# A mixture-of-experts macaron layer on one core: the start of a stage placed inside the stage in front, and gathers with a pause after each pair

**Profile.** The page is one execution under the profiler, slowest core; times in us unless marked ns, Lnnn a source line. Parts: engine busy times, 40 slices in busy tenths (PEclk is TensorE's granted clock), DMA queues, the critical chain, the costliest instruction groups (busy, mean ns, idle before and its releaser), DMA issues.

```text
span 1985.5 us, 35564 instructions
## 1 busy us (share of the span) xinstructions
PE 1483.1 (75%) x11274; PEld 1248.2 (63%) x11275; DVE 1046.6 (53%) x3253; ACT 617.9 (31%) x1254; POOL 836.3 (42%) x1060
## 2 busy tenths in 40 slices
PE   4797787999966878578676877699665547799760
PEld 4796686988854558446564557598544326688550
DVE  4666556644434655557645567244346547384332
ACT  2333223444432323223222323144222112244220
POOL 4553585565532200130083003756333442755646
PEclk9897898999986988779787898799767777899885
DMA  3722323556552112220232012255422443346555
GB/s 117 228 86 78 93 80 108 167 167 158 164 143 59 39 54 86 80 59 23 74 115 69 25 36 84 84 162 161 132 64 74 137 128 105 100 146 163 154 166 177
DMA packets 175218, 215.71 MB, mean 109 GB/s; under 512 B 18800, under 2 KB 156144, under 8 KB 175088
## 3 DMA queue, kind: packets, MB, share of 16 engines
q0 software_dynamic: 28416, 77.63, 14.9%
q1 hardware_dynamic: 100976, 92.32, 14.4%
q10 hardware_dynamic: 45696, 44.05, 6.8%
HBM read 119.56 MB, written 94.37 MB: 108 GB/s over the span
## 4 chain that ended last, share of the span: by engine, by line
PE 54%; DVE 16%; issue 11%; POOL 6%; another core or an unknown queue 6%; ACT 5%; DMA 1%; ACTq 0%; DVEq 0%; POOLq 0%; SPq 0%
PE bank L1468 8%; PE bank L1479 7%; PE bank L1618 7%; PE bank L1480 6%; PE bank L1481 6%; PE bank L1539 4%; POOL queries_high L763 2%; DVE bn_stats L1066 2%; DVE score_maxima L1352 2%; PE bank L1870 2%; PE bank L1813 2%; ACT raw_weights L907 1%; PE bank L1697 1%; DVE score_maxima L1409 1%
## 5 line engine op out<-in xcount | busy, mean ns | idle before, releaser
L746 POOL DMA_INDIRECT rows_and_results<-normalised_by_token,rows_of_slots x336 | 319.3, 950 | 223.2 <-PE bank L1468 134.7
L689 POOL DMA_INDIRECT gathered_results<-slot_results,slot x128 | 121.7, 951 | 389.8 <-DVE combined_rows L1302 282.0
L1250 DVE TENSOR_TENSOR rows_transposed_low<-bank,rows_transposed_high 128x512 fp32r<-128x512 f32 x168 | 116.0, 691 | 268.2 <-ACT rows_transposed_high L836 173.5
L1479 PE MATMUL bank<-expert_gate_up_high,rows_transposed_high 128*128 x672 | 211.3, 314 | 32.4 <-DVE rows_transposed_low L1250 17.4
L761 POOL TENSOR_SCALAR keys_high<-iota,place_in_page_of_choice 128x128 fp32r<-128x128 f32 x96 | 58.0, 604 | 339.6 <-DVE place_in_page_of_choice L1189 332.2
L1480 PE MATMUL bank<-expert_gate_up_low,rows_transposed_high 128*128 x672 | 194.7, 290 | 2.6 <-issue 2.6
L1481 PE MATMUL bank<-expert_gate_up_high,rows_transposed_low 128*128 x672 | 193.5, 288 | 0.0
L1618 PE MATMUL bank<-expert_down,hidden_work 128*128 x672 | 185.3, 400 | 2.6 <-issue 2.0
L1479 PEld LDWEIGHTS bank<-expert_gate_up_high,rows_transposed_high 128*128 128x128 f32 x672 | 132.6, 197 | 46.8 <-issue 45.2
L1479 PE MATMUL bank<-rows_transposed_high,shared_gate_up_high 128*128 128x256 f32 x512 | 160.1, 313 | 0.3 <-DVE hidden_work L1025 0.3
L1480 PE MATMUL bank<-rows_transposed_low,shared_gate_up_high 128*128 128x256 f32 x512 | 153.7, 300 | 0.0
(11 more groups left out here) (275 smaller groups left out, 3694.0 us busy)
## 6 DMA issues: line engine op xcount, KB each, us to landing
slot_results<-rows_and_results ACTq DMA_DIRECT2D x168, 256.0 KB
partial_sums<-rows_and_results SPq DMA_DIRECT2D x96, 256.0 KB, 2.1
rows_and_results<-partial_sums SPq DMA_DIRECT2D x72, 256.0 KB, 3.1
normalised_by_token<-normalised_rows SPq DMA_DIRECT2D x64, 256.0 KB, 2.5
rows_and_results<-in_L_attn_hidden_states SPq DMA_DIRECT2D x32, 256.0 KB, 3.2
normalised_rows<-partial_sums SPq DMA_DIRECT2D x24, 256.0 KB
out<-normalised_rows SPq DMA_DIRECT2D x24, 256.0 KB
rows_and_results<-normalised_by_token,rows_of_slots POOLq DMA_INDIRECT x336
```

The costliest lines, as they stand in the source:

```text
L689: gp.indirect_dma_start(into[:, t, k, :], None, ys[part], bass.IndirectOffsetOnAxis(ap=slot[:, b, k, 2 * i + t:2 * i + t + 1], axis=0))\
L746: gp.indirect_dma_start(rows[:, i % NS, t, :], None, norm_d, bass.IndirectOffsetOnAxis(ap=listed[:, page:page + 1], axis=0))\
L1250: dve.tensor_tensor(flat(xt_l[:, k]), bank[k][:], flat(xt_h[:, k]).bitcast(F32), ALU.subtract)\
L1479: pe.matmul(out_, lh, rh, start=first, stop=False)
```

**Timings so far.**

| | us |
|---|---|
| median of 3 runs (lowest, highest) | 1988.15 (1980.69, 1991.82) |
| the profiled execution, own time | 1987.23 |
| its span, first to last instruction | 1985.5 |
| PE busy | 1483.1 (75%) |
| PEld (weight loads, beside PE) busy | 1248.2 (63%) |
| DVE busy | 1046.6 (53%) |
| POOL busy | 836.3 (42%) |
| ACT busy | 617.9 (31%) |
| mean granted clock of PE, 1.00 is full speed | 0.848 |

**Computes.**

```
x = x + 0.5 * ffn(layernorm(x))
x = x + attention(layernorm(x))
x = x + 0.5 * ffn(layernorm(x))

ffn:  top 2 of 16 experts by (x @ router.T + bias), weights = softmax of the two scores
      out = weighted sum of the two experts' down(silu(gate(x)) * up(x)), plus a shared expert (256 hidden)
attention, 16 heads of 16, for each batch:
      comp = (relu(x[:256] @ W1 + b1) @ W2 + b2), mean over groups of 4 -> 64 rows
      rows 0..255    causal self-attention among themselves
      rows 256..2047 cross-attention to the 64 rows of comp
```

**Change tried.** Four edits.

1. **Chained** token stages (T0_1, T0_2, T0_3): PE, DVE and ACT have no fence between them. The next stage's statistics of blocks 0 to 3, its norms, `apply` of 0 and 1, `turn(0)` and high and low of 0 stand in the last steps of the stage in front. Norm groups are (0,1), (2,3), (4..7) in place of (0,1), (2..7). The routing chunks stand at steps 0, 2, 3, 4, 5 of the host (T0_3: two at step 3). About half of the 32 `invert` products and `list_slots` move to steps 1 to 3 of the stage after the host. `ranks` writes to `bank[1]` in place of `bank[5]`.
2. **Joined** token stages (T1_0, T1_1, T1_2, each behind an A stage without last sums): statistics, norms and turns of the first blocks and `gate_up(0)` stand in the last step of the A stage; `output(6)` writes to `bank[1]`. The fence stays, after them.
3. A0, A1, A2, A3 are **opened** by the stage in front (E0, T1_0, T1_1, E1a): POOL gathers their pairs 0 and 1 ahead of that stage's builds (in an E stage ahead of its end), SP loads their rows, and `attention_head` (combine 0, norm 0, combine 1 on DVE), `attention_apply(0)` on ACT and `rows_turned(0)` on PE stand in the last steps.
4. **Pauses**: in the A stages POOL waits after each pair's four gathers until that pair has landed, `last_pair` included.

T0_0, T1_3, E1b and C keep their form. The diff, cut to its core:

```diff
+            ph["chained"] = bool(kind == "T" and n and phases[-1]["kind"] == "T")
+            ph["joined"] = bool(kind == "T" and n and phases[-1]["kind"] == "A" and not phases[-1]["last"])
+            ph["opens"] = after if after["kind"] == "A" or after["kind"] == "T" and after["joined"] else None
+            ph["next"] = phases[ph["n"] + 1] if ph["kind"] == "T" and phases[ph["n"] + 1]["kind"] == "T" else None
...
+        def output_bank(ph, i):
+            return bank[int(i == PB - 2 and ph["opens"] is not None)]
...
                 gather_pair(last_gath[n % 2], last_in[n % 2], 1, last["b"], n % PB)
+                if ph["kind"] == "A":
+                    gp.wait_ge(last_in[n % 2].sem, (l - n % 2) * 32 + 64)
...
-            def gather(ph):
+            def gather(ph, a, b):
...
                     gather_pair(gath[:, c % 2], gathered[c % 2], 0, ph["b"], i)
+                    gp.wait_ge(gathered[c % 2].sem, (c - c % 2) * 32 + 64)
...
             for ph in phases:
+                if ph["opens"] and ph["kind"] != "A":
+                    if ph["kind"] == "E":
+                        slot_rows(ph)
+                    gather(ph["opens"], 0, 2)
                 if ph["kind"] == "T" and ph["hosts"]:
...
+                    if ph["chained"] or ph["joined"]:
+                        if i in (1, 2):
+                            rows_statistics(ph, 2 + 2 * i)
+                            rows_statistics(ph, 3 + 2 * i)
+                        if i == 2:
+                            layer_norm(ph, 4)
+                    if ph["opens"] and i >= PB - 1:
+                        attention_head(ph["opens"], i - PB + 1)
...
+                    if ph["next"]:
+                        if i == PB - 2:
+                            rows_statistics(ph["next"], 0)
+                            rows_statistics(ph["next"], 1)
+                            layer_norm(ph["next"], 0)
...
                 output(ph, PB - 2)
+                if ph["opens"]:
+                    token_gate_up(ph["opens"], 0)
                 output(ph, PB - 1)
+                if ph["opens"]:
+                    pe.wait_ge(a_out.sem, a_out.done(ph["a"] + PB - 2))
+                    token_turn(ph["opens"], 1)
...
             for ph in phases:
-                fence(pe, "pe", ph["n"])
+                if not ph["chained"]:
+                    fence(pe, "pe", ph["n"])
...
 INVERTED_BY = (0, 4, 8, 13, 18, 25, 32)
+INVERTED_CHAINED = (0, 0, 3, 8, 13, 18, 18)
+INVERTED_LATE = (18, 18, 23, 28, 32)
+INVERTED_LAST = (0, 0, 4, 9, 14, 20, 32)
```

More of the change, by code:

```diff
@@ L83, in freed, with steps @@
         return (g - n + self.head + 1) * self.per
-def steps(eng, n, todo, spans=None, end=None, head=None, between=None):
+def steps(eng, n, todo, spans=None, end=None, head=None, between=None, tail=None):
     last = max(lag for lag, _ in todo)
@@ L514, in tokens @@
                 after = phases[ph["n"] + 1]
-                load_tokens(ph, range({"": 0, "T": PB}.get(before, NS), PB))
+                if ph["joined"]:
+                    for i in range(NS, PB):
+                        sp.wait_ge(outs_stored[i - NS].sem, used(phases[ph["n"] - 1], i, i - NS))
+                        load_tokens(ph, [i])
+                else:
+                    load_tokens(ph, range({"": 0, "T": PB}.get(before, NS), PB))
                 def load_when_stored(i):
@@ L770, in _ @@
                         build(ph["hosts"], n)
-                elif ph["kind"] == "E":
+                elif ph["kind"] == "E" and not ph["opens"]:
                     slot_rows(ph)
                 elif ph["kind"] == "A":
-                    gather(ph)
+                    gather(ph, 2, PB)
                 elif ph["kind"] == "C":
@@ L871, in experts, with tail @@
                                   part_begins(part, before - part["pairs"])))
-                steps(act, ph["pairs"], [(4, store), (0, high), (1, tanh), (3, result)], spans=spans)
+                def tail(i):
+                    if i == 1 and ph["opens"]:
+                        act.wait_ge(e_htr.sem, e_htr.done(ph["e"] + ph["pairs"] - 1))
+                        attention_apply(ph["opens"], 0)
+                steps(act, ph["pairs"], [(4, store), (0, high), (1, tanh), (3, result)], spans=spans, tail=tail)
             def attention(ph):
@@ L952, in self_exps @@
                             high(1)
-                apply(0)
                 high(0)
@@ L1453, in _ @@
             for ph in phases:
-                fence(dve, "dve", ph["n"])
+                if not ph["chained"]:
+                    fence(dve, "dve", ph["n"])
                 {"T": tokens, "E": experts, "C": combine, "A": attention}[ph["kind"]](ph)
```

326 lines of the change are left out of this document (208 added, 118 removed).

**After the run.** Change in run time: -5.7%.

The changed kernel takes 1875.26 us in the median of 4 runs (1869.89 to 1879.54), the kernel before 1989.99 (1980.69 to 1994.02): ratio 0.943, interval 0.941 to 0.945, or 115 us less. The forecast was 1810 with a range of 1778 to 1860. The sign was right, the size 62 us too large, and the time lies outside the range. The profiled execution has a span of 1873.5 us, against 1985.5.

A forecast was written before the change was run, and what follows sets the result against it. No engine was taken to fill the span; stage boundaries, ACT's stalls and POOL's builds and rounds cost time. Terms sum to 173 us off 1987.2, giving 1814, less 4 for PE's clock: 1810, range 1778 to 1860.

The forecast's parts named there:

- Chained stages: Layer 0, T0_0 to E0's first gather: eight blocks take 55.5 us in place of 69.6, first gather at 267, -34.5 us.
- the smaller loss: Layer 0: norms beside POOL's work lose little, since only T0_1 lies beside splits; otherwise about 17 us in place of 34.5.
- Rival 2: Chained stages: DVE is the bound, needing 62 us or more for eight blocks; layer 0 gives 17, total 1832; chance 0.15.
- Stalls of ACT: A0, A1, A2: pauses limit POOL's streaks to four gathers, so ACT's long stalls go; -12, -11, -13 us.
- the stalls are not the streaks' own, or a streak of four does the same on a smaller scale: Rival on ACT's stalls in A0 to A2, E0 and A3: most of their gain doesn't come, total 1866; chance 0.12.
- A3, -23 forecast: A3: DVE sums a pair while POOL gathers the next, rounds take 21.3 us, stage 162 in place of 185; -23 us.
- T1_0 into A1: Boundary from T1_0's last sum to A1's first query product: 16.7 us becomes about 5; -11.5 us.
- E0 (-10.9 for -13.5): E0 to A0's first query product: exit work stands inside E0's tail, -8.5 us; broken streak frees ACT, -5 us.
- E1a into A3: E1a to A3's first query product: same exit gain as E0's, 8.5 us, and a tail stall of 4; -12.5 us.
- A1 into A2: Boundary from A1's last addition to A2's first query product, bound by POOL's builds: 87.4 us becomes 65.5; -22 us.
- A0 into T1_0: A0 to T1_0's first sum: statistics, norms, turns and `gate_up(0)` inside A0 bring that sum to about 17 us; -12 us.
- Rivals 5 and 6: Token stages' PE at half clock, 2024, chance 0.02; POOL's builds set all boundaries, about 1980, chance 0.02.

The follow-up runs named there:

- the fill: Changed kernel with POOL's subtraction for the low weight parts replaced by a fill with zero, leaving that computation out: 1865.2 us, 0.938.
- the run with short norms: Changed kernel with one in place of three refinement rounds of the inverse root in the norms of T0_1, T0_2 and T0_3: 1866.9 us, 0.937.
- the two experiments: Changed kernel with POOL's low-part subtraction replaced by a zero fill, 1865.2 us; changed kernel with one of three inverse-root rounds in chained norms, 1866.9 us.
- The repeated changed kernel: The changed kernel unaltered, run and profiled once more on the same chip as a variant: 1875.2 us, 0.943.

**Why the prediction was wrong, step by step.**

- **Chained stages, -34.5 forecast, -14.7 measured (-17.7 in the mean of ten profiles).** Two steps failed: "sum of block 6 of T0_0 stays at 78.06" and "I take 55.5 us for eight blocks in place of 69.6". In the mean of the ten profiles that sum is at 83.7, T0_1's period is 63.0 us (68.0 in the first profile, 61 in most) and T0_2's 59.2: 5.6, 7.5 and 3.7 us late. The 33 us from there to the placing and the 45 of builds came as forecast. Behind this stand three things. The splits: with the fill the sum is at 77.2 and T0_1's period 60.1, and 8 us of the 17 are gone. The prediction took "the smaller loss, since T0_1 alone lies beside splits", and left out that T0_1's first norm would stand beside them inside T0_0. PE's work was mis-sized: 50 said, 52.05 busy at a clock of 1.00 in the run with short norms and 53.8 at 0.97 in the changed kernel. And the waits for DVE were put inside a total of DVE's work, 52 to 55, which turned out as 46: what counts isn't that total but that the norms stand in its queue ahead of the rows and low parts for which PE waits, and leaving 13 to 14 us of them out gave 12.0. How the 17 us divide among the three isn't shown, since the two experiments overlap. Rival 2, "DVE is the bound of the chained stages", gave 17 for layer 0, with 0.15; its number was right, but DVE was not full, and its slow steps were those beside the splits.
- **Stalls of ACT, -36 forecast, -18.5 measured (-21.6 in the mean of eleven profiles).** The step that failed is "If a stall needs the streak, 13.8 and 12.4 us go". The streak was the cause, as said, but the stall scales with it: a pair is still a streak of four. The rival "the stalls are not the streaks' own, or a streak of four does the same on a smaller scale" was right in its second half. "A0's eight blocks take 138 us" is a misreading without effect on the sum: 736.59 is the addition of block 6, and the last is at 743.13.
- **A3, -23 forecast, -18.0 measured: a nearly right number for a wrong reason.** The gain is in the first block (57.2 to 40.7 us, the stall of 16.3 that ended at 1477 before). The rounds gave nothing (153.0 and 151.5 us for the rest of the stage): "DVE sums a pair while the next is gathered" is false by DVE's own order, in which the combining of block i+4 stands ahead of the last sums. The order could be read before the run. Moved, the rounds took the forecast 21.3 to 24.5 and A3 lost 15.
- **Boundaries.** The mechanisms were right, and the sizes off for different reasons. T1_0 into A1 (-10.5 for -11.5) lacks the 0.8 us by which the prediction read the first query product too late, and so do E0 and E1a. What else E0 (-10.9 for -13.5) and E1a into A3 (-9.2 for -12.5) lack is the stalls in their last blocks, for which 5 and 4 us were booked: from E0's first gather to its last store it is 3.1 us less, from T1_2's placing to E1a's last store 1.5. The exits themselves came as forecast (2.9 us from the last store to the query product, "about 3"). A1 into A2 (-18.1 for -22) had 38.5 us from the placing to the query product, with nothing behind the builds; it is 43.2, while the placing came 1.8 us earlier than forecast. A0 into T1_0 gave -11.9 for -12, but the step that failed there is the 0 for T1_0's own blocks, which took 4.6 us more. The repeated changed kernel has -10.5 and +7.9: of the 12 forecast, 7 are left in one profile and 3 in the other.
- **Rivals 5 and 6** did not come: the clock is 0.85, 0.97 and 0.94 in the three windows of layer 0 and 0.871 in the mean of the run (0.848 before), and the boundaries with builds, T0_3 into E0 and A1 into A2, moved by 14.7 and 18.1 us.
- **The range** was drawn from single rivals. Two of them came true in part at the same time: layer 0 lacks 20 us and the stalls 17. The boundaries lack 12 more, A3 5, and T1_0 with the stretch behind A3 6.5. Together these are the 61 us between the forecast 173 and the measured 112, outside a range that holds each rival alone.

**What to carry to other kernels.**

Before a gain is booked for a wait that goes, read what stands behind it in the queue of each engine involved: twice here (the norms ahead of low parts, the combining ahead of last sums) an engine with 20 to 45% idle time set the pace by its order; for the last sums a run with another order shows it, for the norms only the run with shorter ones. A wait that is added on a queue engine can be the best part of a change: two waits gave 45 us, and halving the streak again some 8 more. When many terms share an optimistic assumption, they miss together, and the range has to hold their sum.

**What the runs showed of the hardware.**

ACT stands still while POOL issues a streak of indirect DMAs with no semaphore of this program behind it: for 12 to 16 us with streaks of 12 in A0, A1 and A2 of the kernel before, 6 to 7 with streaks of eight in E1b, 2 to 5 with four and at most 2.6 with two. In most cases it goes on 0.6 to 3.1 us after the end of the streak's last issue, but not always: the 16.3 us in A3 of the kernel before lie in a streak of 16 and end 2.7 us ahead of its end. It doesn't happen at every streak, and what ACT waits for ("remote") the profile doesn't show; that stays open. A norm step on DVE with two inputs in SBUF took up to 1.26 us beside POOL's subtraction and about 0.5 beside the copy in front of it, but 0.15 to 0.16 beside the fill that replaced the subtraction. Beside POOL's builds, 70 such steps of the changed kernel took 0.14 to 0.38 us, in the median 0.16, as with an idle POOL. By the rule of the Trainium skill that was cited in the prediction (SBUF — State Buffer, section "Who interferes with whom"), a build, which reads SBUF too, should hold such a step; the traces show it for the subtraction and, but for some 0.1 to 0.2 us at a few steps, not for the builds.
